# A recurrence's head moved from the start of a loop trip to the end of the trip in front, with two attention banks of PSUM in place of one side bank

## The chip, the cores and the metric

The kernel runs on one core of one Trainium2 chip. The metric is the device time of one execution in microseconds (us), lower is better. Before the change it is 415.94 us, the median of three runs (415.08 to 416.14). A difference under about 0.3% (1.2 us) can't be told from no change here.

A core has five engines that run side by side, each through its own list of instructions in order, and meet only at semaphores: PE (TensorE, matrix products into PSUM), DVE (VectorE), ACT (ScalarE), POOL (GpSimd) and SP (SyncE, which here issues the transfers).

## The reference, cut to what matters

Eight batches of 256 tokens by 256 features go through four steps, each with a layer norm in front and a residual sum behind:

```python
x = x + _L0_attn_a_ref(_layernorm(x), ...)   # linear recurrence over the tokens
x = x + _L0_ffn_ref(_layernorm(x), ...)      # 256 -> 1024 -> 256, ternary weights, silu(up) * gate
x = x + _L0_attn_b_ref(_layernorm(x), ...)   # 16 heads of 16, causal softmax
x = x + _L0_ffn_ref(_layernorm(x), ...)      # the same feed-forward again
```

The recurrence is the part that the change touches. With `x` the normalised tokens it computes

```python
Bu_re = jnp.einsum('btd,nd->btn', x, gB_re); Bu_im = jnp.einsum('btd,nd->btn', x, gB_im)
new_re = A_re * h_re - A_im * h_im + bu_re   # 32 complex states, one step a token
new_im = A_re * h_im + A_im * h_re + bu_im
y = einsum(H_re, C_re) - einsum(H_im, C_im) + D * x
```

The kernel turns the complex decay into a real one by rotating the inputs with cosine and sine tables, so that one scan along the tokens is left, and rotates the states back behind it.

## The kernel before, in words

Batches are pipelined. Trip b of the main loop holds the attention of batch b, the second feed-forward of batch b - 1, the end of the first feed-forward of batch b + 1, and the recurrence of batch b + 2 with the start of its first feed-forward. There are a first and a second trip of their own, trips 1 to 6, and a last trip. The flag `rec` says that a trip has a recurrence left (trips 1 to 5), `load` that another batch is to be loaded and normalised for it (trips 1 to 4). Each engine has its own function `trip`, and the order of calls in it is the order in which the engine works; nothing reorders it. What a call waits for stands at its start as `wait_ge`.

The recurrence of a batch goes through these calls. DVE: `moments(0, q)` and `normalise(0, q)` (line 743) make the norm. PE: `transpose_norm(0, q)` (line 1185) turns it into one PSUM bank. ACT: `copy_hT(0, q)` (line 539) copies that to SBUF. PE: `input_maps(q)` (line 1194) multiplies it with the input map. DVE: `states(q)` (lines 758 to 764) rotates with two products read from PSUM, adds them and scans. DVE: `rotate_back(q)` (lines 769 and 770). PE: `output_map(q)` (line 1200). DVE: `residual1(q)` (line 779).

PSUM is full: three pairs of banks `ffn_ps`, three banks `att_ps`, and one bank each `att_side` and `ffn_side`. Before the change the transposes and the input map of the recurrence use `att_side`, which the attention uses for its weighted values and its output projection as well. `att_ps` holds scores, logits, projections. The attention's scores of four heads fill all three banks of `att_ps` (`scores`, lines 1267 to 1281), and `row_max` (lines 861 and 864) reads them on DVE before the next four heads may write.

The trip's end on PE is: `up_gate(0, b + 2, (1,))`, `down(1, b - 1, 0)`, `up_gate(0, b + 2, (2,))`, `project_out(b)` (line 1339), `down(1, b - 1, 1)` (line 1235), `up_gate(0, b + 2, (3,))` (line 1222). `up_gate` with piece k makes one pair of column blocks of the feed-forward's up (even k) or gate (odd k) product; DVE's `hidden(f, q, (k,))` reads it (line 791 for even k, 796 for odd). ACT's `high` (line 550) rounds the hidden values to 16 bits, POOL's `hidden_low` (line 415) makes the rest, and `down` needs both.

Of the kernel before, what the change touches and what calls it, by code (L numbers as in the profile page):

```python
# [5 lines left out]
def hybrid_block_kernel(nc, x, nu, theta, b_maps, c_maps, dvec,  # L6
# [44 lines left out]
    with ctx:  # L51
# [480 lines left out]
        def _(act):  # L532
# [108 lines left out]
            def second_trip():  # L641
                tanh(0, 1, 2)
                copy_hT(0, 2)
                high(0, 1, 1)
                tanh(0, 1, 3)
                high(0, 1, 2)
                high(0, 1, 3)
                copy_hT(2, 1)
                max_turned(0)
                biased(1, 0)  # L650
                copy_hT(1, 2)
                biased(1, 1)
                exp(0, 0)
                tanh(0, 2, 0)
                exp(0, 1)
                exp(0, 2)
                copy_heads(0)
                exp(0, 3)
                tanh(0, 2, 1)
                high(0, 2, 0)  # L660

            def trip(b, rec=True):
                if rec:
                    copy_hT(0, b + 2)
# [26 lines left out]
                if rec:  # L691
                    tanh(0, b + 2, 0)
                    tanh(0, b + 2, 1)
                    act.wait_ge(s_dn[1], b)
                    high(0, b + 2, 0)
# [15 lines left out]
            with nc.scalar.Fori(1, B - 2) as b:  # L711
                trip(b)
            trip(B - 2, rec=False)
# [7 lines left out]
        def _(dve):  # L721
# [31 lines left out]
            def states(q):  # L753

                dve.wait_ge(s_bu, q + 1)

                lo, hi = slice(0, 2 * NST), slice(2 * NST, P)
                v.scalar_tensor_tensor(rec[lo, 0], att_side[lo, 0:T], col[lo, 5:6], cos_t[lo, :], ALU.mult, ALU.mult)
                v.scalar_tensor_tensor(rec[lo, 1], att_side[hi, 0:T], col[lo, 12:13], sin_t[lo, :], ALU.mult,
                                       ALU.mult).then_inc(s_rot, 1)  # L760
                dve.wait_ge(s_rot, q * 2 + 1)
                v.tensor_tensor(rec[lo, 2], rec[lo, 0], rec[lo, 1], ALU.add).then_inc(s_rot, 1)
                dve.wait_ge(s_rot, q * 2 + 2)
                v.tensor_tensor_scan(rec[lo, 3], decay[lo, :], rec[lo, 2], 0.0, ALU.mult, ALU.add).then_inc(s_rec, 1)
# [264 lines left out]
            def second_trip():  # L1029
# [31 lines left out]
                moments(3, 0, x3[0])  # L1061

            def trip(b, odd, rec=True, load=True):
# [8 lines left out]
                if rec:  # L1072
                    states(b + 2)
# [26 lines left out]
                normalise_heads(b, 0)  # L1100
                normalise_heads(b, 1)
# [4 lines left out]
                if load:  # L1106
                    normalise(0, b + 3, xin)
# [7 lines left out]
                if rec:  # L1115
                    hidden(0, b + 2, (3,))
                else:
                    row_max(b + 1, 0)

# [57 lines left out]
        def _(pe):  # L1177
# [11 lines left out]
            def input_maps(q):  # L1189
                pe.wait_ge(s_hi[0], q + 1)  # L1190
                for c in range(KD):

                    both = bu_w[:, c].rearrange("p m n -> p (m n)")[:, 2 * NST:6 * NST]
                    ins = t_.matmul(att_side[:, 0:T], both, hT[0][:, c], start=(c == 0), stop=(c == KD - 1))
# [195 lines left out]
            def second_trip():  # L1390
# [33 lines left out]
                project_v(1)  # L1424
                project_out(0)

            def trip(b, odd, rec=True):
                pe.wait_ge(s_x3, b)
                if rec:
                    transpose_norm(0, b + 2)  # L1430
# [6 lines left out]
                if rec:  # L1437
                    input_maps(b + 2)
# [6 lines left out]
                up_gate(1, b - 1, (1,))  # L1445
                if rec:
                    output_map(b + 2)
# [29 lines left out]
                if rec:  # L1477
                    pe.wait_ge(s_hid[1], b * (NE // 2))
                    up_gate(0, b + 2, (1,))
                down(1, b - 1, 0)  # L1480
                if rec:
                    up_gate(0, b + 2, (2,))
                project_out(b)
                down(1, b - 1, 1)
# [42 lines left out]
            trip(B - 3, 1)  # L1527
            trip(B - 2, 0, rec=False)
# [51 lines left out]
```

## Time and profile before

| what | value |
|---|---|
| time, median of three runs | 415.94 us |
| the profiled execution's own time | 417.54 us |
| its span, first to last instruction | 415.8 us |
| a trip, from first score product to first score product (trips 1, 2, 3, 4) | 45.03, 44.57, 44.67, 44.58 us |
| trip 5 | 44.06 us |
| PE busy in trip 3 | 43.81 of 44.67 us |
| DVE busy in trip 3 | 40.84 of 44.67 us |
| ACT and POOL busy in trip 3 | 20.01 and 24.25 us |

The span is what one profiled execution shows; the time of an execution lies 1.74 us above it there. Busy times of PE come from a model of when a product ends, so products next to each other overlap in the record: the time between two starts is what a product costs the queue. A time in brackets behind a row is idle time in front of it, with the instruction that ended it.

### The profile page before, as it was taken

To read this page: it belongs to the slowest core of one execution; us is meant where nothing else is said; L and a number is where in the kernel's file an instruction comes from. 1 tells how busy PE (TensorE), PEld (TensorE's weight loads), DVE (VectorE), ACT (ScalarE), POOL (GpSimd) and SP (SyncE) were. 2 spreads that over 40 slices of the span, in tenths; PEclk is the share of its full clock that TensorE was granted. 3 is DMA by queue.
4 is the path that set the end of the run, shared out by engine and by line. 5 is a ranking of instruction groups with operands and counts; after the bars stand their busy time and mean duration, and the time that the engine had idled before them with its cause. 6 is when DMAs were issued, how large, how long until landed. Compare 5 with 4: busy or idle time off the path is not lost.

```text
span 415.8 us, 8763 instructions
## 1 busy us (share of the span) xinstructions
PE 380.6 (92%) x3205; PEld 287.0 (69%) x3205; DVE 350.7 (84%) x691; ACT 175.5 (42%) x290; POOL 196.4 (47%) x256
## 2 busy tenths in 40 slices
PE   5888987697999999999999999999999989979887
PEld 2455665465876787768876887688777867657475
DVE  7889789858988999899988998899988876976755
ACT  3872240263328342652248133924174326503513
POOL 6226254046516662485428641775256433721613
PEclk9999999989999999999999999999999999998999
DMA  6900192058005410281009310650037002800000
GB/s 206 324 2 0 43 123 43 3 75 104 2 2 77 79 52 2 42 113 39 12 2 124 49 28 2 84 68 27 2 59 97 28 2 43 112 27 2 2 28 25
DMA packets 23092, 22.39 MB, mean 54 GB/s; under 512 B 2963, under 2 KB 22547, under 8 KB 23059
## 3 DMA queue, kind: packets, MB, share of 16 engines
q1 hardware_dynamic: 23062, 21.99, 30.5%
q8 instruction: 19, 0.31, 0.4%
q14 instruction: 11, 0.09, 0.1%
HBM read 7.08 MB, written 2.10 MB: 22 GB/s over the span
## 4 chain that ended last, share of the span: by engine, by line
PE 37%; DVE 35%; issue 11%; POOL 9%; ACT 5%; DMA 1%; SPq 1%; DVEq 1%; POOLq 0%; ACTq 0%
PE ffn_ps L1222 10%; PE ffn_side L1235 5%; DVE nmax L861 5%; PE att_ps L1247 4%; POOL pexp L433 4%; DVE nmax L864 4%; DVE up L791 3%; PE att_ps L1254 3%; PE att_side L1339 3%; DVE hid L796 3%; DVE h L743 3%; ACT pexp L577 3%; PE att_side L1326 2%; POOL hid_lo L415 2%; POOL rstd L393 2%
## 5 line engine op out<-in xcount | busy, mean ns | idle before, releaser
L415 POOL TENSOR_TENSOR hid_lo<-hid,hid_hi 128x512 f16<-128x512 f32 x63 | 74.1, 1181 | 78.9 <-ACT hid_hi L550 62.9
L545 ACT ACTIVATE th<-ffn_ps,k_tanh 128x512 f32<-128x512 f32 x64 | 44.4, 693 | 83.5 <-PE ffn_ps L1222 60.8
L433 POOL TENSOR_SCALAR_AFFINE_SELECT pexp<-pexp 128x512 f32<-128x512 f32 x64 | 53.4, 861 | 24.9 <-ACT pexp L577 24.9
L791 DVE SCALAR_TENSOR_TENSOR up<-th,ffn_ps 128x512 f32<-128x512 f32 x64 | 43.3, 677 | 19.1 <-ACT th L545 17.5
L550 ACT CAST hid_hi<-hid 128x512 f16<-128x512 f32 x60 | 37.5, 625 | 32.1 <-DVE hid L796 17.3
L577 ACT ACTIVATE pexp<-att_ps 128x1024 f32<-128x1024 f32 x64 | 48.9, 826 | 4.9 <-PE att_ps L1303 4.9
L796 DVE SCALAR_TENSOR_TENSOR hid<-up,ffn_ps 128x512 f32<-128x512 f32 x64 | 43.8, 684 | 5.8 <-PE ffn_ps L1222 1.7
L1235 PE MATMUL ffn_side<-wd_q,hid_hi 128*128 128x256 f16 x192 | 43.5, 273 | 3.6 <-POOL hid_lo L415 2.1
L390 POOL TENSOR_SCALAR vs<-mv 128x2 f32<-128x2 f32 x32 | 6.5, 204 | 78.4 <-DVE mv L737 51.0
L1235 PE MATMUL ffn_side<-wd_q,hid_lo 128*128 128x256 f16 x192 | 43.4, 273 | 0.0
L861 DVE TENSOR_REDUCE nmax<-att_ps 128x4 f32<-128x1024 f32 x32 | 39.0, 1220 | 3.0 <-PE att_ps L1271 3.0
L1222 PE MATMUL ffn_ps<-h1T_hi,wg_q 128*128 128x256 f16 x128 | 29.8, 273 | 1.8 <-DVE up L791 1.8
L1222 PE MATMUL ffn_ps<-h1T_hi,wu_q 128*128 128x256 f16 x128 | 30.5, 278 | 0.6 <-issue 0.5
L1222 PE MATMUL ffn_ps<-h1T_lo,wu_q 128*128 128x256 f16 x128 | 30.3, 276 | 0.0
L1222 PE MATMUL ffn_ps<-h3T_hi,wu_q 128*128 128x256 f16 x128 | 29.7, 273 | 0.2 <-DVE up L791 0.2
L1222 PE MATMUL ffn_ps<-h3T_hi,wg_q 128*128 128x256 f16 x128 | 29.7, 273 | 0.0
L1222 PE MATMUL ffn_ps<-h1T_lo,wg_q 128*128 128x256 f16 x128 | 29.7, 272 | 0.0
L1222 PE MATMUL ffn_ps<-h3T_lo,wu_q 128*128 128x256 f16 x128 | 29.6, 272 | 0.0
L1222 PE MATMUL ffn_ps<-h3T_lo,wg_q 128*128 128x256 f16 x128 | 29.6, 272 | 0.0
L393 POOL TENSOR_TENSOR rstd<-vs,expo 128x2 f32<-128x2 f32 x32 | 23.7, 739 | 2.7
L1235 PEld LDWEIGHTS ffn_side<-wd_q,hid_hi 128*128 128x128 f16 x192 | 18.7, 98 | 8.4 <-POOL hid_lo L415 3.2
L743 DVE TENSOR_SCALAR h<-x,mv,rstd 128x256 f32<-128x256 f32 x48 | 17.5, 408 | 7.7 <-POOL rstd L393 7.7
(212 smaller groups left out, 891.4 us busy)
## 6 DMA issues: line engine op xcount, KB each, us to landing
w_f<-parts SPq DMA_DIRECT2D x48, 128.0 KB, 4.7
q_even<-parts SPq DMA_DIRECT2D x24, 128.0 KB, 4.0
k_even<-parts SPq DMA_DIRECT2D x24, 128.0 KB, 5.2
xin<-in_x SPq DMA_DIRECT2D x8, 256.0 KB, 2.8
out<-x SPq DMA_DIRECT2D x7, 256.0 KB, 2.2
w_f<-in_w_up SPq DMA_DIRECT2D x1, 1024.0 KB, 7.6
w_f<-in_w_gate SPq DMA_DIRECT2D x1, 1024.0 KB, 9.7
w_f<-in_w_down SPq DMA_DIRECT2D x1, 1024.0 KB, 12.2
```

Source lines behind the costliest of these rows:

```text
L393: g.tensor_tensor(rstd[:, n_], vs[:, n_], expo[:, 0:1].to_broadcast([P, TT]), ALU.pow).then_inc(s_rstd[n_], 1)
L415: g.tensor_tensor(hid_lo[:, 2 * u:2 * u + 2], hid[:, u % 2], hid_hi[:, 2 * u:2 * u + 2], ALU.subtract).then_inc(s_hlo[f], 1)
L433: g.affine_select(out=blocks, in_=blocks, compare_op=ALU.is_ge, fill=0.0, base=0, pattern=[[0, HG], [1, P]], channel_multiplier=-1).then_i ...
L545: a.activation(th[:, u % 2], ffn_ps[2 * u % 3][:, :], ACT.Tanh, scale=k_tanh[:, 0:1]).then_inc(s_th[f], 1)
L550: a.copy(hid_hi[:, 2 * u:2 * u + 2], hid[:, u % 2]).then_inc(s_hhi[f], 1)
L577: a.activation(pexp[:, k % 2, c0:c1], src, ACT.Exp).then_inc(s_exp, 1)
L743: v.tensor_scalar(h[m][:, t], src[:, t], mv[:, m, t, 0:1], rstd[:, m, t:t + 1], ALU.subtract, ALU.mult).then_inc(s_h[m], 1)
L791: v.scalar_tensor_tensor(up1[:, u % 2], th[:, u % 2], 1.0, ffn_ps[k % 3][:, :], ALU.add, ALU.mult).then_inc(s_up1[f], 1)
L796: v.scalar_tensor_tensor(hid[:, u % 2], up1[:, u % 2], KHID, ffn_ps[k % 3][:, :], ALU.mult, ALU.mult).then_inc(s_hid[f], 1)
L861: v.tensor_reduce(nmax[:, 1, hs], att_ps[:, 0:2, :].rearrange("p a (h k) -> p (a h) k", k=T), AX.X, ALU.max, negate=True).then_inc(s_max, 1)
L1222: ins = t_.matmul(ffn_ps[k % 3][:, e % 2], (wu_q, wg_q)[j][:, c, e * P:(e + 1) * P], src[:, c], start=(c == 0 and part == 0), stop=(c == K ...
L1235: ins = t_.matmul(out, src[:, e, t * P:(t + 1) * P], wd_q[:, e], start=(e == 0 and part == 0), stop=(e == NE - 1 and part == 1))
```

## The change

`transpose_norm(0, b + 3)` and `input_maps(b + 3)` now stand at the end of trip b, ahead of `down(1, b - 1, 0)` and behind `project_out(b)`, where `transpose_norm(0, b + 2)` and `input_maps(b + 2)` stood in the first part of the trip before. They write `att_ps[:, 0]` and `att_ps[:, 1]` in place of `att_side`. ACT's `copy_hT(0, ...)` goes with them. On DVE `normalise(0, b + 3)` moves between the two calls of `normalise_heads`, and `states(b + 3)` becomes the last call of the trip. Since the first score products of the next trip overwrite `att_ps`, PE now waits ahead of them until the two products of `states` have read the bank (`s_rot`); the wait for `s_x3` that stood there guards `att_side`, and moves to `output_map`. The second trip gets the same calls for batch 3 at its end, and ACT's loop is one trip shorter, with that trip written out behind it.

```diff
 # ACT, trip
-            def trip(b, rec=True):
-                if rec:
-                    copy_hT(0, b + 2)
+            def trip(b, rec=True, load=True):
...
                 if rec:
                     tanh(0, b + 2, 0)
+                if load:
+                    copy_hT(0, b + 3, att_ps[:, 0])
+                if rec:
                     tanh(0, b + 2, 1)
...
 # DVE, second trip and trip
                 moments(3, 0, x3[0])
+                states(3, att_ps[:, 1])
...
                 row_max(b, 2)
-                if rec:
-                    states(b + 2)
                 dve.wait_ge(s_xbo, b + 1)
                 residual_halves(b + 1)
...
                 normalise_heads(b, 0)
+                if load:
+                    normalise(0, b + 3, xin)
                 normalise_heads(b, 1)
...
                 take_v(b + 1)
-                if load:
-                    normalise(0, b + 3, xin)
...
+                if load:
+                    states(b + 3, att_ps[:, 1])
...
 # PE, second trip and trip
                 project_v(1)
+                transpose_norm(0, 3, att_ps[:, 0])
                 project_out(0)
+                input_maps(3, att_ps[:, 1])
...
-            def trip(b, odd, rec=True):
-                pe.wait_ge(s_x3, b)
-                if rec:
-                    transpose_norm(0, b + 2)
+            def trip(b, odd, rec=True, load=True):
+                if rec:
+                    pe.wait_ge(s_rot, b * 2 + 5)
                 scores(b, 0, odd)
...
                 up_gate(0, b + 1, (7,))
-                if rec:
-                    input_maps(b + 2)
                 scores(b, 2, odd)
...
                 up_gate(1, b - 1, (1,))
+                pe.wait_ge(s_x3, b)
                 if rec:
                     output_map(b + 2)
...
+                if load:
+                    transpose_norm(0, b + 3, att_ps[:, 0])
                 down(1, b - 1, 0)
...
                 project_out(b)
+                if load:
+                    input_maps(b + 3, att_ps[:, 1])
                 down(1, b - 1, 1)
```

On PE, at the seam between two trips, the order before was this (`h` is the norm, `ident` the unit matrix that turns it; the two rows of L1222 open and close the last piece of `up_gate`, and `v_ready`, `stacks_in` are the attention's inputs):

```order
L1222 MATMUL ffn_ps<-h1T_hi,wg_q 128x256 [waits gated_up0_ready]
...
L1222 MATMUL ffn_ps<-h1T_lo,wg_q 128x256
L1183 ISA [waits x3_ready]
L1185 MATMUL att_side<-ident,h 128x128 [waits norm0_ready]
L1185 MATMUL att_side<-ident,h 128x128
L1183 REGISTER_ALU
...
L1261 ISA
L1267 MATMUL att_ps<-causal,ident_b 128x2x128 [waits v_ready,stacks_in]
L1271 MATMUL att_ps<-k_even,q_even 128x256 x2
```

and now it is this, from the output projection on (`h0T` and `bu_w` are the copied norm and the input map, `wd_q` the down weights):

```order
L1343 MATMUL att_side<-wo_s,oT 128x256 [waits attention_ready]
...
L1198 MATMUL att_ps<-h0T,bu_w 128x256 [waits norm0T_copied]
L1198 MATMUL att_ps<-h0T,bu_w 128x256
L1239 MATMUL ffn_side<-wd_q,hid_hi 128x256
...
L1226 MATMUL ffn_ps<-h1T_hi,wg_q 128x256 [waits gated_up0_ready]
...
L1435 REGISTER_ALU
L1265 ISA [waits inputs_rotated]
L1271 MATMUL att_ps<-causal,ident_b 128x2x128 [waits v_ready,stacks_in]
```

The four transposes have left the seam, the input map stands ahead of the second half of `down`, and a wait for DVE's rotated inputs stands right behind the last piece of `up_gate`.

On DVE, at the same seam, the order before was this (`hid` is piece 3 of `hidden`, `nmax` the row maxima of the first four heads):

```order
L816 SCALAR_TENSOR_TENSOR x<-ffn_side,k_down,x_0 128x512 [waits down1_done]
L794 REGISTER_ALU
L796 SCALAR_TENSOR_TENSOR hid<-up,ffn_ps 128x512 [waits gated_up0_ready,up_gate0_done]
L860 REGISTER_ALU
L861 TENSOR_REDUCE nmax<-att_ps 128x4 [waits scores_done]
```

and now it is this (`rec` holds the steps of `states`):

```order
L819 SCALAR_TENSOR_TENSOR x<-ffn_side,k_down,x_0 128x512 [waits down1_done]
L797 REGISTER_ALU
L799 SCALAR_TENSOR_TENSOR hid<-up,ffn_ps 128x512 [waits gated_up0_ready,up_gate0_done]
L761 SCALAR_TENSOR_TENSOR rec<-att_ps,col,cos_t 64x256 [waits input_maps_done]
L762 SCALAR_TENSOR_TENSOR rec<-att_ps,col,sin_t 64x256
L764 ISA
L765 TENSOR_TENSOR rec<-rec 64x256 [waits inputs_rotated]
L766 REGISTER_ALU
L767 SCALAR_TENSOR_TENSOR rec<-decay,rec 64x256 [waits inputs_rotated]
L863 REGISTER_ALU
L864 TENSOR_REDUCE nmax<-att_ps 128x4 [waits scores_done]
```

The four instructions of `states` now stand between piece 3 of `hidden` and the first row maxima; before, they stood behind the third row maxima and ahead of the residual of the first feed-forward.

## Rows read from the trace of the kernel before

**Rows 1.** Trip 3, and a part of it: us, busy time (instructions), clock, DMA.
```profile
core 0: us, PE busy (x) PEld busy (x) DVE busy (x) ACT busy (x) POOL busy (x), PEclk, DMA share, GB/s
192.82:237.49 44.67, 43.81 (x393) 34.77 (x391) 40.84 (x80) 20.01 (x34) 24.25 (x31) 1.00 0.32 48
193.69:204.95 11.26, 11.26 (x104) 9.83 (x103) 11.04 (x18) 3.59 (x6) 5.75 (x7) 1.00 0.13 47
```
**Rows 2.** Waits of PE in trip 3: total us, times, longest.
```profile
PE att_side L1200 <- DVE rec_o L770: 0.4, 1, 0.4
PE att_side L1290 <- DVE x L779: 0.2, 1, 0.2
```
**Rows 3.** Timeline of the seam into trip 3: start us, us, engine, line.
```profile
192.39 0.60 PE L1185 MATMUL att_side<-ident,h 128*128 128x128 f32 x4
192.59 0.69 DVE L796 SCALAR_TENSOR_TENSOR hid<-up,ffn_ps 128x512 f32<-128x512 f32 x1
192.82 0.27 PE L1267 MATMUL att_ps<-causal,ident_b 128*128 128x256 bf16 x1
193.69 1.23 DVE L861 TENSOR_REDUCE nmax<-att_ps 128x4 f32<-128x1024 f32 x1 [0.41 <-PE att_ps L1271]
```
**Rows 4.** Timeline of DVE in trip 3, first part.
```profile
202.18 0.68 DVE L864 TENSOR_REDUCE nmax<-att_ps 128x4 f32<-128x512 f32 x1
202.78 0.47 DVE L758 SCALAR_TENSOR_TENSOR rec<-att_side,col,cos_t 64x256 f32<-64x256 f32 x1
203.26 0.48 DVE L759 SCALAR_TENSOR_TENSOR rec<-att_side,col,sin_t 64x256 f32<-64x256 f32 x1
...
204.95 0.48 DVE L804 SCALAR_TENSOR_TENSOR x<-ffn_side,k_down,x 128x256 f32<-128x256 f32 x1
...
205.81 0.47 DVE L804 SCALAR_TENSOR_TENSOR x<-ffn_ps,k_down,x 128x256 f32<-128x256 f32 x1
```
**Rows 5.** Timeline of PE, ACT and POOL in trip 3, first part.
```profile
198.97 1.03 PE L1194 MATMUL att_side<-h0T,bu_w 128*128 128x256 f32 x4
199.83 0.27 PE L1267 MATMUL att_ps<-causal,ident_b 128*128 128x256 bf16 x1
...
203.12 0.27 PE L1235 MATMUL ffn_side<-wd_q,hid_hi 128*128 128x256 f16 x1
...
205.20 0.27 PE L1235 MATMUL ffn_ps<-wd_q,hid_lo 128*128 128x256 f16 x1
...
207.88 1.13 PE L1200 MATMUL att_side<-c_w,rec_o 128*128 128x256 f32 x4 [0.43 <-DVE rec_o L770]
...
201.17 0.62 ACT L550 CAST hid_hi<-hid 128x512 f16<-128x512 f32 x1 [1.44 <-DVE hid L796]
...
201.86 1.16 POOL L415 TENSOR_TENSOR hid_lo<-hid,hid_hi 128x512 f16<-128x512 f32 x1 [0.90 <-ACT hid_hi L550]
```
**Rows 6.** Timeline of the end of trip 2, DVE and then PE.
```profile
184.32 0.45 DVE L894 STREAM_TRANSPOSE oT<-o 128x256 f32<-128x256 f32 x1
...
186.73 0.45 DVE L894 STREAM_TRANSPOSE oT<-o 128x256 f32<-128x256 f32 x1
...
188.34 0.72 DVE L743 TENSOR_SCALAR h<-xin,mv,rstd 128x256 f32<-128x256 f32 x2
...
188.04 1.89 PE L1339 MATMUL att_side<-wo_s,oT 128*128 128x256 f32 x8
```
**Rows 7.** Timeline of the seam between the second trip and trip 1.
```profile
103.22 0.27 PE L1267 MATMUL att_ps<-causal,ident_b 128*128 128x256 bf16 x1
...
103.49 0.25 DVE L737 BATCH_NORM_AGGREGATE mv<-stats 128x2 f32<-128x6 f32 x2
```
**Rows 8.** Stretches with PE idle, or at a lower clock (columns of Rows 1).
```profile
393.00:394.00 1.00, 0.00 (x0) 0.00 (x0) 0.93 (x4) 0.00 (x0) 0.00 (x0) 1.00 0.00 0
368.80:373.30 4.50, 2.59 (x23) 1.83 (x24) 3.83 (x6) 0.00 (x0) 0.79 (x2) 0.99 0.17 55
83.00:87.00 4.00, 4.00 (x20) 2.89 (x19) 1.73 (x3) 0.84 (x2) 0.00 (x0) 0.57 0.00 0
```

More of the change, by code:

```diff
@@ L660, in second_trip @@
                 high(0, 2, 0)
-            def trip(b, rec=True):
-                if rec:
-                    copy_hT(0, b + 2)
+                copy_hT(0, 3, att_ps[:, 0])
+            def trip(b, rec=True, load=True):
                 tanh(0, b + 1, 2)
@@ L710, in _ @@
             second_trip()
-            with nc.scalar.Fori(1, B - 2) as b:
+            with nc.scalar.Fori(1, B - 3) as b:
                 trip(b)
-            trip(B - 2, rec=False)
+            trip(B - 3, load=False)
+            trip(B - 2, rec=False, load=False)
             last_trip(B - 1)
@@ L751, in low, with states @@
                                 hT_hi[m][:, :, :], ALU.subtract).then_inc(s_lo[m], 1)
-            def states(q):
+            def states(q, bu=att_side):
                 dve.wait_ge(s_bu, q + 1)
                 lo, hi = slice(0, 2 * NST), slice(2 * NST, P)
-                v.scalar_tensor_tensor(rec[lo, 0], att_side[lo, 0:T], col[lo, 5:6], cos_t[lo, :], ALU.mult, ALU.mult)
-                v.scalar_tensor_tensor(rec[lo, 1], att_side[hi, 0:T], col[lo, 12:13], sin_t[lo, :], ALU.mult,
+                v.scalar_tensor_tensor(rec[lo, 0], bu[lo, 0:T], col[lo, 5:6], cos_t[lo, :], ALU.mult, ALU.mult)
+                v.scalar_tensor_tensor(rec[lo, 1], bu[hi, 0:T], col[lo, 12:13], sin_t[lo, :], ALU.mult,
                                        ALU.mult).then_inc(s_rot, 1)
@@ L1187, in transpose_norm, with input_maps @@
                 ins.then_inc(s_tr[m], 1)
-            def input_maps(q):
+            def input_maps(q, out=att_side):
                 pe.wait_ge(s_hi[0], q + 1)
@@ L1193, in input_maps @@
                     both = bu_w[:, c].rearrange("p m n -> p (m n)")[:, 2 * NST:6 * NST]
-                    ins = t_.matmul(att_side[:, 0:T], both, hT[0][:, c], start=(c == 0), stop=(c == KD - 1))
+                    ins = t_.matmul(out[:, 0:T], both, hT[0][:, c], start=(c == 0), stop=(c == KD - 1))
                 ins.then_inc(s_bu, 1)
@@ L1526, in _ @@
                 trip(b + 1, 0)
-            trip(B - 3, 1)
-            trip(B - 2, 0, rec=False)
+            trip(B - 3, 1, load=False)
+            trip(B - 2, 0, rec=False, load=False)
             last_trip(B - 1, 1)
```

## The prediction

> **What bounds the kernel now.** I read the busy shares by trip first, then the waits of PE, then the timeline at the places that the change touches. Trip 3, from its first score product to that of trip 4, is 44.67 us long, and PE is busy for 43.81 of it [rows 1]; all of its listed waits are 0.4 us ahead of the output map and 0.2 us ahead of the turned maxima [rows 2]. DVE is busy for 40.84 us, but not evenly: between the first row maxima and the residual of the first feed-forward it is busy for 11.04 of 11.26 us [rows 1], so in that stretch DVE has no slack either. A trip therefore has two parts. In the first, from the first score to the output map (192.82 to 207.88 [rows 3, 5], 15.06 us), DVE and PE are both full and PE waits for DVE at the end. In the second, from there to the last piece of the up and gate products, PE is full and the others follow it. What is taken from PE helps only where PE is the later of the two; what is added to PE in the second part costs its whole length.
>
> **The change part by part.** Five seams between trips change: into trip 1, and into trips 2, 3, 4 and 5.
>
> *The seam.* Let S be the moment at which PE would start the next product behind piece 3 of the gate. Before, PE turned the norm there: 192.39 to 192.82, 0.43 us, and the first score followed [rows 3]. Now PE waits for the two rotating products of DVE's `states`, and on DVE these stand behind `hidden` piece 3, which itself waits for PE's last gate product. So nothing can run ahead: it is a chain through both engines. From the rows: `hidden` starts 0.20 after S (192.59 against 192.39 [rows 3]); it holds DVE for 0.60 before a first rotating product starts, by the instruction that stood in front of that one (202.18 to 202.78 [rows 4]); the second rotating product starts 0.48 later and takes 0.48 [rows 4]; and handing over to another engine takes 0.04 to 0.07 by two rows (ACT starts at 201.17 behind a `hidden` like this one; POOL at 201.86 behind ACT's end at 201.79 [rows 5]), of which I take 0.06. That is 0.20 + 0.60 + 0.48 + 0.48 + 0.06 = 1.82 us in which PE has nothing to do. Bounds: 1.7 with the shortest handover and a shorter `hidden`, 2.0 with a handover of 0.2. Behind the waiting instruction on PE stand all scores, then the up and gate pieces; DVE's row maxima wait for the scores.
>
> *The work that moves into PE's full part.* Four transposes, 0.43 us [rows 3], now stand ahead of `down`, and four input map products, 0.86 us (198.97 to 199.83 [rows 5]), behind the output projection. Neither meets a wait there: the norm that the transposes read is made on DVE right behind the first heads, ending at 184.32 + 0.45 + 0.72 = 185.5 at most [rows 6], and PE reaches the place at about 185.4 (188.04 less 24 products of 0.109 us, that step being 205.20 less 203.12 over 19 products [rows 5, 6]), with the half it needs first done by then. The second heads come 0.72 later, at 187.18 + 0.72 = 187.90, and PE's output projection now wants them at 188.04 + 0.43 = 188.47 [rows 6]: 0.57 us of cover, and that is what hides the moved norm; without it the projection would start late by the rest. ACT's copy costs nothing: the tanh behind it on ACT needs a piece that PE makes only after half of `down`, 16 products or 1.75 us behind the transposes, and the input map that wants the copy comes after the output projection on top of that. POOL's skip and SP's load wait for the moved norm and come earlier, not later; their order is unchanged. So per trip PE's second part grows by 0.43 + 0.86, and the 0.43 only changes places with the seam.
>
> *The work that leaves the first part.* PE loses the input map (0.86 us) there, DVE loses `states` (203.26 + 1.69 - 202.78, 2.17 us [rows 4]). I count almost no gain, for this reason. DVE is free for the row maxima only 1.69 - 0.48 - 0.06 = 1.15 us after the first score starts (the rest of `states`: 204.95 against 203.26 [rows 4]); before it was 0.87 (193.69 against 192.82 [rows 3]). So DVE's full stretch starts 0.28 later against PE. At its end stands the last low half of the hidden values: DVE, ACT at 201.17, POOL from 201.86 to 203.02, and PE's product that needs it starts at 203.12 [rows 5]. That had at most 0.1 us of slack, 0.05 behind the handover. Now PE comes there 0.86 earlier and the low half 0.28 later, so PE waits, and goes on 0.23 later than before. The second half of `down` then ends at 205.20 + 0.27 + 0.23 = 205.70, and DVE's second residual, which started at 205.81 because `states` stood in front of it [rows 4, 5], can start at 205.74. What is left of 2.17 us is 0.07. The output map follows the same chain, so it comes 0.07 earlier. Bounds: 0.28 late, if the residual finds no gain at all, to 1.29 early (0.86 and the 0.43 that PE waits ahead of the output map [rows 5]), if the low half were not the tie; I take the 0.07, which the rows nearest to the place give.
>
> *The seam into trip 1.* There PE stands idle anyway until the attention's residual is read. The statistics behind it end at 103.74, and the next DVE instruction overlaps them by 0.08 at most: first rotating product at 103.66, the second done at 104.62, first score at 104.68 against 103.22 [rows 7, 4]: 1.46 us late. Transposes and input map fit into PE's waits there.
>
> *The sum.* Trips 1 to 4 each end with a changed seam and carry the moved work: 4 x (1.82 + 0.86) = 10.72 us. The seam into trip 1: 1.46. Trips 1 to 5 gain 0.07 each: -0.35. Together +11.8 us on the profiled execution, 417.54 to 429.4 (span 415.8 to 427.6). That execution lies 1.6 us above the median of the runs; I add the same 11.8 to the median, 415.94, and get 427.8 us, 2.8% slower.
>
> **The rivals.**
>
> *The first part does get shorter.* If the low half of the hidden values is not what holds PE, each of trips 1 to 5 keeps the 0.86 us of the input map and loses the 0.43 us wait: 5 x (1.29 - 0.07) = 6.1 us less than forecast, 421.7 us. For it speaks that 2.17 us really leave DVE ahead of the residual; against it, that DVE's full stretch ends ahead of that place and is shifted late as a whole, 11.04 of 11.26 us busy [rows 1].
>
> *The new wait lowers PE's clock.* In the stretch from 368.8 to 373.3 PE was busy for 2.59 of 4.50 us, and right behind such a stretch the granted clock falls to 0.5 (the level of 1.2 in place of 2.4 GHz): from 83 to 87 the mean is 0.57, which costs 4 x 0.43 = 1.7 us [rows 8]. At five seams that is 8.6 us more, 436.4. Against it: PE stood still for the whole of 393 to 394 and more around it, 1.9 us together, and the clock stayed at 1.00 [rows 8]; a seam's 1.82 us stands between full stretches too. By the Trainium skill ("TensorE: Matmul & The Clock Gate", Part 1, the section on the warmup) half speed is the state that the array falls back to and sustained activity releases full speed; by that rule gaps of PE can cost more than their length, and 83 to 87 agrees, while 393 to 394 shows that a gap of this length by itself did not do it.
>
> *DVE paces the loop: the other side.* If a trip were as long as DVE's own list and PE merely followed, the moved `states` would cost nothing, since DVE does the same work per trip; it would fill the 0.41 us in which DVE waits ahead of the first row maxima [rows 3], and PE's 0.66 us of waits [rows 2] would go: 5 x 0.66 = 3.3 us faster, 412.6. This decides if DVE has done `hidden` piece 3 at least 1.6 us before PE is through with its last piece. For it speaks DVE's full first part; against it, that piece 3 reads what PE finishes last, and that DVE idles for 3.8 us a trip where PE idles for 0.86 [rows 1].
>
> *The wait is already over when PE comes to it.* Then the seam costs nothing and the lost 0.86 is covered in the first part: about 416. It would need `states` to stand ahead of piece 3 on DVE, and it stands behind.
>
> **How the numbers follow.** Forecast 0.76, the shorter first part 0.10, the clock 0.07, DVE pacing 0.04, no cost 0.03. The forecast's own range is 426 to 430 (the bounds of the seam, 1.7 and 2.0 at five places, and of the first part, 0.28 late). The range reaches half way to the shorter first part, 424.0, and to 430.5 above; it leaves out the clock and most of the other rivals. A measurement of this kernel tells about 0.3% from no change, 1.2 us. Faster by more than that: 0.04; within it: 0.03; slower: 0.93.
>
> **What would show it.** In the profile after: PE idle for about 1.8 us behind piece 3 of the gate at five seams, put down to DVE's rotating product; DVE without its wait ahead of the first row maxima; new waits of PE in the first part of the trip, ahead of piece 0 of the second feed-forward and ahead of the last quarter of the first half of `down`, 0.86 + 0.23 = 1.1 us together; the wait ahead of the output map smaller, but the stretch from first score to output map about as long as before, near 15.0 us; a trip of about 47.3 us; trip 5 about 44.0. The forecast is wrong if that stretch is shorter by half a microsecond or more, if PE's new wait is under 1.5 us, or if the granted clock falls at the seams.

## The result, and the profile after

The changed kernel takes 436.34 us (median of four runs, 432.99 to 437.58) against 415.51 us (414.83 to 416.14): 4.8% slower, ratio 1.0478, 95% interval 1.0444 to 1.0513. The forecast was 427.8 us, with a range up to 430.5. The direction was right, and the size was wrong: +20.8 us came where +11.8 were forecast. The profiled execution took 435.68 us (span 433.9) against 417.54 (415.8), 18.1 us more. It is these 18.1 us that the traces can account for. The runs of the changed kernel lie 4.6 us apart, the two slowest at a mean granted clock of 0.984 and the fastest at 0.992, so the rest of the 20.8 may be further falls of the clock; no trace shows them.

The trips of the changed kernel, from first score to first score, with one stretch behind the seam into trip 3 (columns as in [rows 1]):

```profile
103.38:153.80 50.42, 46.51 (x390) 35.46 (x391) 42.38 (x80) 20.06 (x34) 24.09 (x31) 0.97 0.24 38
153.80:202.32 48.52, 44.58 (x390) 34.68 (x391) 42.23 (x81) 19.99 (x34) 24.62 (x31) 1.00 0.29 46
202.32:253.06 50.74, 46.51 (x390) 35.54 (x391) 42.14 (x79) 20.06 (x34) 24.07 (x31) 0.97 0.26 43
253.06:301.11 48.05, 44.58 (x390) 34.68 (x391) 41.79 (x80) 19.99 (x34) 24.15 (x31) 1.00 0.28 45
301.11:345.12 44.01, 42.75 (x382) 33.65 (x383) 37.17 (x70) 19.47 (x33) 18.89 (x22) 1.00 0.27 39
203.00:207.90 4.90, 4.90 (x34) 3.60 (x32) 3.35 (x6) 1.19 (x2) 1.52 (x2) 0.65 0.15 54
```

Before, trips 1 to 5 took 45.04, 44.56, 44.67, 44.57 and 44.13 us (the 44.06 in the table ahead of the prediction is 44.13 by this count). The forecast was 47.3 for a trip and 44.0 for trip 5. Trip 5 is there to 0.01 us. The four others are not, and they are not alike: trips 1 and 3 each hold a stretch in which the granted clock fell to 0.50, half speed. The last row shows it for trip 3, with a mean of 0.65 over 4.9 us that hold the whole fall and some time on either side.

PE's waits in trip 4, which has no such stretch (us in total, times, longest; compare [rows 2]):

```profile
PE att_ps L1271 <- DVE rec L762: 1.9, 1, 1.9
PE att_ps L1189 <- DVE h L746: 0.7, 1, 0.7
PE ffn_side L1239 <- POOL hid_lo L415: 0.3, 1, 0.3
PE att_side L1204 <- DVE rec_o L773: 0.2, 1, 0.2
PE ffn_ps L1226 <- DVE up L794: 0.2, 1, 0.2
```

The first line is the seam's wait, near the forecast. The second stands nowhere in the forecast. Here is its place at the end of trip 4, in the timeline of GpSimd, VectorE and PE (start us, us, engine, line; compare [rows 6]):

```profile
288.54 2.43 POOL L415 TENSOR_TENSOR hid_lo<-hid,hid_hi 128x512 f16<-128x512 f32 x2
289.19 1.92 DVE L746 TENSOR_SCALAR h<-xin,mv,rstd 128x256 f32<-128x256 f32 x2
290.01 0.44 PE L1189 MATMUL att_ps<-ident,h 128*128 128x128 f32 x2
291.17 0.44 PE L1189 MATMUL att_ps<-ident,h 128*128 128x128 f32 x2 [0.72 <-DVE h L746]
```

The moved norm takes 1.92 us where it took 0.72 [rows 6], and all but its last 0.14 us lies beside GpSimd's two low-half operations. Each of its two instructions ends 0.15 us behind the GpSimd operation next to it (289.96 behind 289.81, 291.12 behind 290.97). The second pair of transposes starts 1.16 us behind the first.

### The profile page after: what moved, and what is told of

The parts are those of the page before. It is cut to its first block, busy times and chain, and to the rows that moved or that the text cites. A ratio compares the mean times of both kernels' runs of the same rounds, so it can differ in the third digit from the quotient of the medians.

```text
span 433.9 us, 8752 instructions
## 1 busy us (share of the span) xinstructions
PE 386.6 (89%) x3205; PEld 288.1 (66%) x3205; DVE 356.0 (82%) x691; ACT 175.4 (40%) x290; POOL 196.5 (45%) x256
## 4 chain that ended last, share of the span: by engine, by line
DVE 30%; PE 24%; issue 20%; POOL 16%; ACT 5%; DMA 1%; SPq 1%; POOLq 0%; DVEq 0%; ACTq 0%
PE ffn_ps L1226 6%; POOL hid_lo L415 5%; POOL pexp L433 4%; DVE nmax L864 4%; PE att_ps L1251 3%; PE ffn_side L1239 3%; ACT pexp L577 3%; DVE h L746 3%; POOL rstd L393 3%; PE ffn_ps L1239 2%; DVE up L794 2%; DVE hid L799 2%; DVE nmax L867 2%; DVE stats L735 2%; PE att_side L1343 2%
## 5 line engine op out<-in xcount | busy, mean ns | idle before, releaser
L1226 PE MATMUL ffn_ps<-h1T_hi,wg_q 128*128 128x256 f16 x128 | 31.3, 282 | 1.8 <-DVE up L794 1.8
L1226 PE MATMUL ffn_ps<-h1T_lo,wg_q 128*128 128x256 f16 x128 | 31.2, 282 | 0.0
L1271 PE MATMUL att_ps<-causal,ident_b 128*128 128x256 bf16 x64 | 17.9, 279 | 14.0 <-DVE rec L762 7.5
```

Of the source, the lines that this page charges most:

```text
L1226: ins = t_.matmul(ffn_ps[k % 3][:, e % 2], (wu_q, wg_q)[j][:, c, e * P:(e + 1) * P], src[:, c], start=(c == 0 and part == 0), stop=(c == K ...
L1271: t_.matmul(att_ps[:, j, :].rearrange("p (h k) -> p h k", h=2)[:, :, P:T], ident_b[:, :], m2, start=True, stop=False, skip_group_check=True)
```

## The experiments

My theory, once the traces lay side by side, had three parts: the norm is held up by GpSimd at its new place; PE's new pause in the seam sometimes brings the clock down; the rest is the forecast's own sum. The rivals were that the norm's place beside the other engines' work costs it and not GpSimd, that the clock falls on its own, and that the sum itself was wrong.

**GpSimd's part.** In the changed kernel the two low-half operations were cut to 2 of 128 columns:

```diff
-                hidden_low(1, b - 1, 2)
-                hidden_low(1, b - 1, 3)
+                hidden_low(1, b - 1, 2, 2)
+                hidden_low(1, b - 1, 3, 2)
```

> The changed kernel, with GpSimd's two operations for the low halves of hidden pieces 2 and 3 cut to 2 of 128 columns in the trips (so the low half of the hidden state is left uncomputed for the rest). Theory (the moved normalise shares something with GpSimd, which is why two take 1.92 us and not 0.72): the two take about 0.72 us again, PE's wait of 0.72 at the transposes goes, and a trip is some 0.75 shorter, four trips 3 us: near 433, with the clock's drops as before. Rival (the place among the other engines' work costs it, not GpSimd): it stays near 1.9 us and the time near 436.

Measured: 431.15 us (429.06 to 432.59), 5.2 us less than the changed kernel. The end of trip 4 now reads:

```profile
285.45 0.69 DVE L746 TENSOR_SCALAR h<-xin,mv,rstd 128x256 f32<-128x256 f32 x2
286.18 0.60 PE L1189 MATMUL att_ps<-ident,h 128*128 128x128 f32 x4
```

All four transposes run on, without a wait, and trip 4 is 46.96 us for 48.05: 1.09 us a trip, where I had expected 0.75. Of it 1.00 lies at the transposes, which take 0.60 us from the first one's start to the last one's end instead of 1.60, so the cut gains next to nothing elsewhere. Over four trips this is 4.4 us.

**The same move in the kernel before.** Only the norm was moved on VectorE:

```diff
                 normalise_heads(b, 0)
+                if load:
+                    normalise(0, b + 3, xin)
                 normalise_heads(b, 1)
...
                 take_v(b + 1)
-                if load:
-                    normalise(0, b + 3, xin)
```

> The kernel before, with VectorE's normalise of the recurrence alone moved to where the change has it, between the second heads' operations. Theory (it meets GpSimd's work there): the two instructions take about 1.9 us for 0.72, VectorE is late by up to 1.2 us a trip, and PE, which the recurrence's transposes keep tied to it at the top of the next trip, shows up to 1.2 us of it: between no change and 420. Rival (it stays 0.72 us there): the two instructions take 0.72 and the time is 415.5 within 0.3%.

Measured: 419.80 us (418.25 to 424.47), ratio 1.0107 [1.0051, 1.0164] (here and below, the brackets hold the 95% interval). Trips 1 to 4 take 45.63, 45.33, 45.46 and 45.34 us, 0.6 to 0.8 more than before. In trip 4's timeline GpSimd again lies over the norm, and the second heads come late for the output projection:

```profile
275.57 2.43 POOL L415 TENSOR_TENSOR hid_lo<-hid,hid_hi 128x512 f16<-128x512 f32 x2
276.22 1.93 DVE L743 TENSOR_SCALAR h<-xin,mv,rstd 128x256 f32<-128x256 f32 x2
280.24 1.99 PE L1339 MATMUL att_side<-wo_s,oT 128*128 128x256 f32 x8 [0.51 <-DVE oT L894]
```

So moving the norm alone makes the kernel about 1% slower. The norm takes 1.21 us longer; less the 0.57 us of cover that the forecast named, 0.64 should reach PE. PE waits 0.51, and the trip is 0.77 longer.

**The clock.** In the seam of the changed kernel, PE got products that nobody reads:

```diff
+                    pe.wait_ge(s_vr, b + 1)
+                    stay_busy(8)
                     pe.wait_ge(s_rot, b * 2 + 5)
```

> The changed kernel, with PE given eight products of 512 columns whose result nobody reads in the seam, behind the last gate piece and ahead of the wait for the scan (about 1.7 us of work where PE waits 1.8 to 2.1). Theory (the drops of the granted clock behind the seams come from PE's pause there, and cost 2.2 to 2.3 us each): no window behind a seam has a clock under 0.9, the four trips are all near 48.1, the time is near 431 and repeats closely from run to run. Rival (the clock falls for another reason): trips of 50.4 to 50.7 are still among them, and the time stays near 436.

Measured: 434.73 us (433.01 to 436.76), 1.6 us less than the changed kernel, but the ranges of the two overlap almost wholly, so no gain is shown. No stretch of the trips has a lower clock in the profiled execution; trip 1 takes 48.57 us for 50.42 and trip 3 49.08 for 50.74. But 431 was not reached. Three things stand against the gain there. The clock fell in the second trip at 82 us, and the way to trip 1 took 38.53 us for 36.85. It fell also at another place, from 389 to 396 us, where the changed kernel's had been full:

```profile
389.00:396.00 7.00, 6.12 (x28) 3.96 (x29) 5.62 (x11) 0.58 (x1) 0.00 (x0) 0.52 0.00 0
```

And in the seam into trip 3 PE's timeline shows a pause that the profile puts down to no other engine, which made trip 2 49.75 us (trip 3 besides has 0.56 us of waiting for a transfer):

```profile
201.62 1.90 PE L1351 MATMUL att_ps<-ident_b 128*128 128x512 bf16 x8 [1.64 <-issue]
```

With GpSimd's operations cut as well:

> Both edits together: the filling products in the seam, and GpSimd's two operations in the trips cut to 2 columns (the low half of the hidden state is left uncomputed for the rest). Theory (contention and clock together are all that the forecast lacked): what is left is the forecast's own sum, trips of 47.2 to 47.4 and a time of 427 to 428. Rival (something else lengthens the trips): trips above 47.8 and over 430.

Measured: 430.00 us (429.18 to 430.96); trips of 47.48, 48.55, 47.40 and 46.96. Three of four are near where the forecast had them (47.2 to 47.4; the fourth trip is 0.24 shorter); trip 2 holds 1.52 us of the same pause, which neither theory had, and the time missed 427 to 428.

**The scan ahead of the other work.** In the changed kernel, VectorE's four scan operations were put in front of the feed-forward residual and hidden piece 3:

```diff
                 moments(3, b, x3[odd])
+                if load:
+                    states(b + 3, att_ps[:, 1])
                 ffn_residual(1, b - 1, x3[1 - odd], x4)
...
                     hidden(0, b + 2, (3,))
-                if load:
-                    states(b + 3, att_ps[:, 1])
```

> The changed kernel, with VectorE's four scan operations of the next recurrence put ahead of the feed-forward residual and the last hidden piece, right behind the attention moments. Theory (PE's wait in the seam is the scan's place at the end of VectorE's queue): PE's wait at the first score goes, no clock falls behind a seam, VectorE reaches the first row maxima up to 1.9 us behind the scores where it now is 1.15 behind, so a trip is about 47.0 (1 us less than the 48.05 of the fourth trip), and the time is 427 to 430. Rival (the operations cost the trip wherever they stand in that queue): trips of 48 and over, and about 434.

Measured: 435.82 us (432.37 to 436.74), no gain over the changed kernel. My theory missed the time. PE's wait for the scan went at the seams into trips 2 to 5, and no fall of the clock lies behind a seam in the profiled execution; two trips did come out at 47.10 and 46.89 us, but the others at 50.24 and 48.37, and trip 5 at 45.89 for 44.01. The timeline behind the seam into trip 5, and a wait of PE in trip 4, say in part why:

```profile
299.40 1.16 POOL L415 TENSOR_TENSOR hid_lo<-hid,hid_hi 128x512 f16<-128x512 f32 x1 [0.86 <-ACT hid_hi L550]
299.55 1.89 DVE L746 TENSOR_SCALAR h<-x,mv,rstd 128x256 f32<-128x256 f32 x2
257.32 0.28 PE L1226 MATMUL ffn_ps<-h3T_hi,wu_q 128*128 128x256 f16 x1 [1.11 <-DVE up L794]
```

The delay pushed another norm, that of the second feed-forward, against another GpSimd operation: 1.89 us for 0.73 in the changed kernel. It happens in trips 2, 4 and 5, and in each of them PE waits 1.11 us for it later; the stretch from first score to output map takes 16.99, 16.99 and 16.91 us there, and 14.77 and 14.75 in trips 1 and 3. The two short trips are the ones in whose seam PE stood still all the same: 2.10 us for the scan into trip 1, and 1.71 us of the unexplained pause into trip 3. So nothing was gained by taking the wait away, as the rival had it.

**The scan left where it was.** The changed kernel, with norm, transposes and map moved, the map in its old bank (and there behind the second half of `down`), and the scan in the next trip as before:

```diff
+                if rec:
+                    states(b + 2)
...
-                if load:
-                    states(b + 3, att_ps[:, 1])
...
-                if rec:
-                    pe.wait_ge(s_rot, b * 2 + 5)
...
-                    input_maps(b + 3, att_ps[:, 1])
+                    pe.wait_ge(s_x3, b + 1)
+                    input_maps(b + 3)
```

> The changed kernel with the norm, transposes and input map of the recurrence at the end of the trip in front, the map in the bank of before, but the scan left where it was, in the next trip behind the third row maximum. Theory (the seam's wait belongs to the scan and its bank, the rest of the loss to PE's full second part and the norm beside GpSimd): no wait at the first score, no fall of the clock at seams, the first part not shorter, a trip of about 46.2 (1.6 over before) and 422. Rival (without the input map the first part does get shorter): trips near 45.0 and 418.

Measured: 425.33 us (424.35 to 425.89), ratio 1.0210 [1.0168, 1.0252]; trips of 46.60, 46.51, 46.61 and 46.53. No wait at the first score, no fall in the trips. That is 3 us and 0.3 to 0.4 us a trip more than my theory. The 1.96 us over before in trip 4 are the 0.86 of the map that is not regained and 1.09 of the norm beside GpSimd (measured in the changed kernel), which together make 1.95. The first part does not get shorter: from first score to output map it takes 15.15 us for 15.05, with the map gone from it. Moving the scan on top of that costs another 1.52 us a trip, and the falls.

**The map's time in the first part.** In the kernel before, the map was cut to one product of 2 columns:

```diff
-                    input_maps(b + 2)
+                    input_maps(b + 2, 2)
```

> The kernel before, with the input map of a trip cut to one product of 2 columns (the rest of the recurrence's input is left uncomputed): 0.86 us of PE's first part taken out. Theory of the forecast (PE only comes sooner to what VectorE and GpSimd set in this part, so nothing is regained): trips stay at 44.4 to 44.6, PE waits up to 0.8 us more, and the time is within 1 us of before. Rival (the first part is PE's work): trips of 43.7 and 411 to 412.

Measured: 416.68 us, ratio 1.0003 [0.9979, 1.0027], trips of 44.84, 44.55, 44.66 and 44.56. With 0.86 us of PE's work gone, trips 2 to 4 are the same to 0.01 us (trip 1 is 0.20 shorter; a 0.26 us wait for a transfer is missing there). In trip 4 PE has a new wait of 0.32 us for GpSimd's low half, which is the tie that the forecast named.

**The pause without a releaser.** It came up in the seam into trip 3 alone, which is where the loop of two trips jumps back. It came up in the kernel before as well, when I filled PE's pauses of the second and the last trip (here the second):

```diff
                 output_map(2)
+                stay_busy(4, ffn_ps[2])
                 scores(0, 2, 0)
                 transpose_norm(2, 1)
+                stay_busy(2, ffn_ps[2])
                 scores(0, 3, 0)
+                stay_busy(4, ffn_ps[2])
...
                 turn_max(0)
+                stay_busy(7, ffn_ps[2])
```

> The kernel before, with products of 512 columns whose result nobody reads put into PE's pauses of the second trip (4, 2, 4 and 7 of them, ahead of the third and fourth scores, the queries' projection and the transposes) and of the last trip (3 ahead of each of three scores). Theory (PE's pauses bring the clock down, at 83 and at 373 us in the kernel before, each fall some 1.6 us): the fall at 83 goes, that at 373 goes or comes later, and the time is 412.5 to 414. Rival (the falls come on their own): both stay, 415.5 to 416.

Measured: 417.80 us, ratio 1.0037 [1.0018, 1.0057]: 0.4% slower, against both expectations. The fall at 83 us was gone and the way to trip 1 was 35.25 us for 36.70; the fall at 373 came later, at 396, and another at 416. But trips 2 and 3 took 46.48 and 45.57, with pauses of 1.71 and 0.73 us. In all kernels so far the pause went with one row of the page, the instruction queue (packets, MB, share). The first row here is from the kernel before, the second from the changed kernel:

```profile
q8 instruction: 19, 0.31, 0.4%
q8 instruction: 28, 0.46, 0.5%
```

The kernels with 19 packets had no pause, and those with the pause had 28; the changed kernel has 28 too, and at this place a longer wait than at the seams beside it, 2.13 us for 1.85. So I moved the loop without giving PE work: 17 products of 2 columns ahead of it, in the kernel before.

```diff
                 output_map(2)
+                tiny(9)
...
                 turn_max(0)
+                tiny(8)
```

> The kernel before, with 17 products of 2 columns, whose result nobody reads, put into PE's two longest pauses of the second trip: they do hardly any work, and move PE's loop behind them by 34 instructions, as far as the filling products of the earlier run did. Theory (PE's stalls without a releaser, 1.7 and 0.7 us there, come from where the loop stands in PE's instructions: its jump back has to load code again): the instruction queue counts 28 packets and not 19, the second trip of the loop shows a stall at its end and is 46.5 for 44.6, and the time is 1.5 to 3 us over before. Rival (those stalls came from the filling work or the clock): 19 packets, no stall, within 0.5 us of before.

Measured: 418.62 us (418.54 to 419.18), ratio 1.0073 [1.0044, 1.0101], 28 packets, trips 2 and 3 at 46.38 and 45.11, and in PE's timeline:

```profile
192.96 0.65 PE L1185 MATMUL att_side<-ident,h 128*128 128x128 f32 x4 [1.62 <-issue]
```

So the place of the loop alone makes the pause. The time has other parts besides: trips 2 and 3 are 2.3 us longer together, a fall of the clock at 16 us brings the second trip 0.7 us later, and the fall at 83 us was gone here as well, with products that do hardly any work; the way to trip 1 took 35.22 us. The Trainium skill ("Runtime: NRT & Kernel Launch", Instruction fetch mechanics) says that a branch whose target is not among the pages held makes the engine wait for that page to be loaded; nine more packets and 1.62 us at the jump agree. The change puts four transposes and the four products of an input map ahead of the loop, 16 instructions with their weight loads. I took as many away again in the changed kernel:

```diff
-                stay_busy(11)
+                busy32(2)
                 output_map(1)
                 transpose_norm(2, 0)
-                stay_busy(3)
+                stay_busy(2)
```

> The changed kernel, with PE's loop put back to where it stood: ahead of it 11 filling products of the first trip are replaced by 2 in f32 of about the same length, and one more goes, which takes away the 16 instructions that the change put ahead of the loop. Theory (the reload of code at the loop's jump lengthens the change's third seam): 19 instruction packets for 28, the wait at 202 is 1.85 for 2.13 and is not followed by a fall of the clock, trip 2 is 48.05 for 48.52 and trip 3 48.05 for 50.74, and the time is near 433. Rival (the place of the loop does not matter here): trip 2 stays near 48.5 and the time near 436.

Measured: 435.23 us (432.31 to 436.27), not told apart from the changed kernel. There are 19 packets, the wait in the seam into trip 3 is 1.84 us, trip 2 is 48.22 and trip 3 is 48.44, so the mechanism was read rightly; but the clock fell behind the seam into trip 1 (2.11 us of waiting, a trip of 50.21) and this time behind the seam into trip 4, whose wait was 1.85 us, and trip 4 took 49.68. The reload is thus worth 0.3 us here, since PE waits in the seam in any case.

**What is left of the forecast.** Loop put back and GpSimd's operations cut:

> The same, and GpSimd's two operations in the trips cut to 2 columns besides (the low half of the hidden state is left uncomputed for the rest): the norm's contention and the reload of code are both gone, and the seams wait as forecast. Theory (these two and the clock are all that the forecast lacked): trips of 47.0, with a fall of the clock behind the first seam at most, and 428 to 429.5. Rival (something else is in the trips): trips 2 to 4 at 47.5 and over, 430.5 or more.

Measured: 430.46 us (426.84 to 432.79). Trips 1 to 4, in one execution in which no seam was followed by a fall (columns as in [rows 1]):

```profile
103.28:151.03 47.75, 44.48 (x391) 34.75 (x392) 40.88 (x80) 20.09 (x34) 22.21 (x31) 1.00 0.25 40
151.03:198.14 47.11, 44.21 (x390) 34.76 (x391) 40.71 (x80) 19.99 (x34) 22.44 (x31) 1.00 0.29 46
198.14:245.48 47.34, 44.30 (x390) 34.77 (x391) 40.89 (x80) 19.99 (x34) 22.50 (x31) 1.00 0.30 45
245.48:292.43 46.95, 44.20 (x391) 34.75 (x391) 40.54 (x80) 19.99 (x34) 22.27 (x31) 1.00 0.31 45
```

They sum to 189.15 us, 10.31 more than the 178.84 of the kernel before; the forecast's sum for these four trips was 4 x (1.82 + 0.86 - 0.07) = 10.44. So the trips came out as the theory has it. The median did not, 430.46 for 428 to 429.5. The time scatters by 6 us, and with it the mean clock, from 426.84 us at 0.996 to 432.14 at 0.980; in the profiled execution (428.79 us) the clock fell at other places, at 78 us, from 381 to 389 and at the end.

**A version that might beat both.** The kernel before with three filling products in f32 and four in bf16 in the second trip, and as many instructions taken away ahead of them:

```diff
-            stay_busy(12)
+            busy32(1)
+            stay_busy(7)
...
-                stay_busy(11)
+                busy32(2)
...
+                busy32(1, ffn_ps[2])
...
+                stay_busy(2, ffn_ps[2])
...
+                busy32(1, ffn_ps[2])
...
+                busy32(1, ffn_ps[2])
+                stay_busy(2, ffn_ps[2])
```

> The kernel before, with PE's pauses of the second trip filled (three products in f32 and four in bf16), and as many instructions taken away ahead (11 and 5 filling products of the first trips replaced by 2 and 1 in f32), so that the loop stands where it stood. Theory (the filling took the clock's fall at 83 us away in the earlier run, and only the place of the loop gave it back): 19 instruction packets, no stall in the loop, no fall before 100 us, the entry 1.4 us shorter: 414.0 to 415.0. Rival (the fall comes back later in the program): 415.5 to 416.5.

Measured: 415.24 us (414.87 to 416.78, twelve runs), ratio 0.9992 [0.9977, 1.0008]: no difference. In the profiled execution all went as the theory has it, 19 packets, no pause, no fall anywhere and a way to trip 1 of 35.26 us; but of seventeen runs of the kernel before beside it four also had a mean clock of 1.00, at 414.8 to 415.3 us. A fall that only some runs have is worth little in the median. Nor is it shown that the filling took the fall at 83 us away: it was gone in those runs too, and in the kernel with products of 2 columns. I know of no version here that beats the kernel before.

## Why the prediction was wrong, by its own steps

- **The seam: right to 0.2 us.** 1.82 us forecast, bounds 1.7 to 2.0. Counted as the forecast counts, from where PE would start its next product to the first score, it is 2.02 into trips 2 and 4, 1.83 into trip 5, and 2.30 into trip 3, where the loop jumps back and the reload of code adds to it (2.00 with the loop put back). The idle times that the profile lists (1.85, 1.85, 1.67 and 2.13; 2.11 into trip 1) are about 0.17 shorter, because they begin at the modelled end of the product in front.
- **The map that moves: right.** 0.86 us a trip, not regained; shown by the kernel without the map and by the one that leaves the scan.
- **The first part: the tie right, the gain a little larger than forecast.** First score to output map takes 14.85 us in trip 4 (253.06 to 267.91) for 15.06 before; the forecast was 0.07 less, it is 0.21 less. PE's new waits ahead of the second feed-forward's piece and the low half are listed as 0.19 and 0.32; between starts of products they cost 0.36 and 0.48, 0.84 together where 1.1 was forecast. The product that needs the low half comes 10.27 us behind the first score for 10.29 before, where 0.23 later was forecast. With the seam up to 0.2 us longer than forecast and the first part 0.14 shorter, the agreement of the four trips' sum to 0.13 us is in part luck.
- **"Neither meets a wait there": this step failed.** I priced the moved norm by where it had stood, 0.72 us [rows 6], and asked what stands beside it on VectorE's own queue, not who works on the other engines. Its two instructions measure 764 and 1239 ns at the new place; PE waits 0.72 us ahead of the second transposes, and the trip is 1.09 us longer. This was the largest single miss, 4.4 us. Its sign could have been read blind. The kernel before shows GpSimd at its low halves just where the norm was to go, and, in the second trip, the norm beside GpSimd's masks:

```profile
184.03 2.38 POOL L415 TENSOR_TENSOR hid_lo<-hid,hid_hi 128x512 f16<-128x512 f32 x2
93.62 2.50 POOL L433 TENSOR_SCALAR_AFFINE_SELECT pexp<-pexp 128x512 f32<-128x512 f32 x4
93.70 1.34 DVE L743 TENSOR_SCALAR h<-xin,mv,rstd 128x256 f32<-128x256 f32 x2 [0.99 <-POOL rstd L393]
```

  The Trainium skill ("SBUF — State Buffer", Who interferes with whom) has VectorE and GpSimd share a pair of ports that one of them holds for a whole instruction while the other waits, and counts `tensor_scalar`, which the norm is, among the VectorE operations that can take it. 1.92 us beside full GpSimd operations, 0.69 beside cut ones, and two instructions that each end right behind GpSimd's agree.
- **The clock: this step failed too.** The sum put it at nothing, and I gave the rival 0.07 on the strength of one row without a fall [rows 8]. In the four profiled executions without filling products in the seam and with the scan at its end (the changed kernel, the one with GpSimd cut, and both with the loop put back) 5 of 20 seams were followed by a fall; in the two with filling products, none of 10. The rival's price of 1.7 us a fall was right to 0.1: in the rows below, from first score to output map, trips 1 and 3 of the changed kernel take 16.41 us with a fall, and trip 3 with the loop put back takes 14.79 without (GpSimd is whole in both), so a fall costs 1.6. Its count of five falls was not right: the profiled execution has two falls behind seams. That the rival's time, 436.4 us, is the measured one is chance: it has three falls too many and lacks the norm's 4.4 us. A case between, one or two falls, was missing among the rivals, and the range ended below two.

```profile
103.38:119.79 16.41, 15.78 (x129) 12.50 (x129) 12.97 (x23) 4.25 (x7) 5.42 (x8) 0.90 0.00 1
202.32:218.73 16.41, 15.78 (x129) 12.58 (x129) 12.72 (x22) 4.25 (x7) 5.40 (x8) 0.90 0.06 18
202.53:217.32 14.79, 14.11 (x129) 11.72 (x129) 12.71 (x23) 4.28 (x7) 5.73 (x8) 1.00 0.07 18
```

- **The seam into trip 1: near, and hidden by the clock in the profiled pair.** 1.46 us forecast, 0.15 measured there (36.85 us from the first score of the second trip, for 36.70). But the kernel before has a fall at 83 us [rows 8] that costs it 1.4 (35.22 to 35.26 us where it is missing), while the changed kernel's came at 77, where PE waits anyway: with the loop put back, no fall comes in the second trip, and the way still takes 36.86. Without a fall that counts it is thus 1.6 us longer, and with one at 81 to 83 in both (38.44 with GpSimd cut, 36.70 before) 1.7.
- **The loop's place: not in the forecast.** It costs the changed kernel 0.3 us in trip 2. In the kernel before, where PE has no pause at the jump that could cover it, trips 2 and 3 grew by 2.3 us together (17 small products) and 2.8 us (17 filling ones).

Trips 1 to 4 of the changed kernel can be set against the kernel with the loop put back and GpSimd cut (50.42, 48.52, 50.74, 48.05 against 47.75, 47.11, 47.34, 46.95): 2.67, 1.41, 3.40 and 1.10 us more. The norm is 1.09 in each, the falls are 1.6 in trips 1 and 3, and the reload is 0.3 in trip 2. In trip 3 there is one more wait, for a transfer of the turned row maxima, that the other kernel does not have there:

```profile
228.48 0.61 PE L1307 MATMUL att_ps<-w_f 99*128 99x256 bf16 x4 [0.56 <-DMA w_f<-nmax_t]
```

It is not the fall's doing, as the kernel with filling products has the same 0.56 in trip 3 without a fall. These terms leave 0.15 us at most in any trip. With the 10.31 us of that other kernel they are the +18.9 of the four trips. The span's +18.1 has besides the +0.15 of the way in, -0.12 in trip 5, and -0.80 behind trip 5, where the fall at 373 us of the kernel before has no counterpart.

What stays open: which seam is followed by a fall, and whether the pause brings it. Falls came behind waits of 2.11, 2.13, 2.13, 2.11 and 1.85 us, and none behind others of 1.67 to 2.27. The filling products speak for the pause, on two profiled executions only, and 5 of 20 against none of 10 is too few to show it; against it speaks that the fall at 83 us went with products that do hardly any work. Falls behind trip 5 come in profiled executions of kernels with and without filling (381 to 389, 385 to 392, 389 to 396 us) and are not explained.

## What to carry to other kernels

When an instruction is moved, price it by what the other engines do at its new place, GpSimd for a VectorE instruction above all, and look in the trace for the same line beside such work: its longest duration there is a better price than its median (here 1.34 us beside other GpSimd work, against 0.72; the new place cost 1.92). A wait through two engines at a seam can be read to 0.2 us from rows, but a pause put into an engine that was full may cost more than its length, so the clock belongs into the range with a real weight. Compare the instruction queue's packets before and after: a loop that has moved by a few instructions may have to load its code again when it jumps back.

## What the runs showed of the hardware

- A norm of 128x256 in f32 takes 0.40 us on VectorE by itself, and 0.76 and 1.24 us where GpSimd works on the hidden values beside it, in the kernel before with the norm moved as in the changed one. The norm of the second feed-forward went from 0.73 us for two instructions to 1.89 us in the same way. Beside operations cut to 2 columns the first norm takes 0.37 and 0.41 us.
- 34 instructions ahead of a loop that do hardly any work made its one jump back cost 1.62 us on PE and two trips 2.3 us; 19 instruction packets became 28.
- The granted clock fell to half for 3 to 7 us at a time, and not at the same place in every kernel: in the second trip at 77 to 83 us, in the tail at 373, 381 or 389, or not at all. A fall behind a seam cost 1.6 us; one at 77 us, where PE waits anyway, cost nothing that can be seen. Beside the last kernel, runs of the kernel before at a mean clock of 1.000 took 414.8 to 415.3 us, and three of the four at 0.991 or 0.992 took 415.9 to 417.1.
